# A decoder layer with experts: when rows are zeroed, weights split and sums loaded

### Which function is being tuned?

```python
x = x + attn(layernorm(x), W_Q, b_Q, W_K, b_K, W_V, b_V, W_O, b_O)
x = x + conv(layernorm(x), k, skip, ctx, ctx, 8)      # skip + causal convolution, 8 ranks
h = layernorm(x)
p = softmax(h @ gate_w.T); w, idx = top_k(p, 4); w = w / w.sum()
shared = (silu(g) * u) @ shared_down.T * sigmoid(h @ shared_gate_vec.T)   # 704 wide
sparse = sum over the 4 experts: (silu(g_e) * u_e) @ expert_down[e].T * w_e  # 176 wide
x = x + shared + sparse
```

### What was edited?

Five things. (1) `xs` shrinks from 12 x 3584 rows to 16 x 2048 + 128; it is zeroed in 16 transfers, by quarters of the ranks within each expert, four transfers per group of tokens, the first in the second group's steps and the last in the fourth's, instead of four in the first group and eight in the second; each scatter waits for its own group's. (2) ScalarE makes the weights' high halves at the end of a step of the first group, behind the exponentials, instead of near its start. (3) VectorE's output buffer of the slot loop has four entries instead of three. (4) The three sums are loaded one by one, in the order in which they become complete, in pieces of four sequences; VectorE adds 12 pieces instead of 24. (5) The shared expert's last block (64 of 128 rows) is multiplied as two halves of sequences on two halves of rows, and the gates and ups of `unit(3, 0)` are issued around the last slot's transposition.

```diff
-FILL = 7 * 4 * 128
-ROWS = -(-(EXPERTS * TOKENS + SLOTS * 128) // FILL) * FILL
+ROWS = EXPERTS * TOKENS + 128
+PARTS = 4
-YBUFS = 3
+YBUFS = 4
+SUMS = 3
+LAST_SUMS = [(SLOTS + i) % SUMS for i in range(SUMS)]
...
+def shared_bank(k, i):
+    return (i + (SLOTS if k == GROUPS - 1 else 0)) % 2
...  SyncE
-            def fill(n):
-                rows = rows_dram[n * FILL:(n + 1) * FILL, :].rearrange("(n p r) d -> p n r d", p=128, r=4)
-                sp.dma_start(rows, zeros[:].unsqueeze(1).to_broadcast([128, FILL // 512, 4, XW])).then_inc(zero_filled, 16)
+            def fill(q, part):
+                es = slice(part * EXPERTS // PARTS, (part + 1) * EXPERTS // PARTS)
+                rows = rows_dram[0:EXPERTS * TOKENS, :].rearrange("(e q p r) d -> q p e r d", q=GROUPS, p=128, r=4)[q]
+                sp.dma_start(rows[:, es], zeros[:].unsqueeze(1).to_broadcast([128, EXPERTS // PARTS, 4, XW])).then_inc(zero_filled[q], 16)
...
-                if p >= 4:
-                    if p == 4:
-                        sp.wait_ge(zero_ready, 1)
-                    fill(p - 4)
+                if p == PAIRS - 1:
+                    sp.wait_ge(zero_ready, 1)
+                    sp.dma_start(rows_dram[EXPERTS * TOKENS:ROWS, :], zeros[:, 0, :]).then_inc(zero_filled[0], 16)
...
-                    if g == 1:
-                        fill(p + 4)
+                    if g < GROUPS - 1 and p < PARTS:
+                        fill(g - 1, p)
+                    if g == GROUPS - 1:
+                        fill(g - 1 + p // PARTS, p % PARTS)
...
-            for i in range(YBUFS):
-                sp.wait_ge(y_stored[i], 16 * ((SLOTS - i + YBUFS - 1) // YBUFS))
-
-            for j in range(BATCH // 2):
-                for i in range(YBUFS):
-                    rows = sums_dram[i][j * 256:(j + 1) * 256, :]
-                    sp.dma_start(ys[j][:, i], rows.rearrange("(b p) d -> p b d", b=2)).then_inc(ys_loaded[j], 16)
+            for i in LAST_SUMS:
+                sp.wait_ge(y_stored[i], 16 * len(range(i, SLOTS, SUMS)))
+                for j in range(GROUPS):
+                    rows = sums_dram[i][j * GT:(j + 1) * GT, :]
+                    sp.dma_start(ys[j][:, i], rows.rearrange("(b p) d -> p b d", b=GB)).then_inc(ys_loaded[i][j], 16)
...  TensorE
-                for b in range(GB):
+                for b in (0, 2, 1, 3):
+                    rows = slice(0, 128)
+                    if i == SCH - 1:
+                        rows = slice(128 - SLAST, 128) if b < 2 else slice(0, SLAST)
                     last = nc.tensor.matmul(banks[6 + b // 2][:, (b % 2) * D:(b % 2 + 1) * D],
-                                            hs[n % 2][:, b * 128:(b + 1) * 128], dns[:, i, :],
+                                            hs[n % 2][rows, b * 128:(b + 1) * 128], dns[rows, i, :],
...
-                if s == SLOTS + 1:
-                    unit(GROUPS - 1, 0)
                 if s >= 2:
                     slot_down(s - 2, experts[(s - 2) % 4])
+                if s == SLOTS:
+                    shared_up(GROUPS - 1, 0, ups=False)
                 if 1 <= s <= SLOTS:
                     slot_turn(s - 1)
+                if s == SLOTS:
+                    shared_up(GROUPS - 1, 0, gates=False)
...  ScalarE, step(g, p, live, first)
-                if first and p < PAIRS - 1:
-                    split_hi(2 * p + 2)
-                    split_hi(2 * p + 3)
                 beside_first(g, p, live)
...
                 if live(1):
                     exps(0)
                     exps(1)
+                if first and p < PAIRS - 1:
+                    split_hi(2 * p + 2)
+                    split_hi(2 * p + 3)
...  GpSimd, scatter(g, lo, hi)
                 pool.wait_ge(dest_ready, g + 1)
+                pool.wait_ge(zero_filled[g], 16 * (PARTS + (g == 0)))
...  VectorE, the end
-                if i >= 2:
-                    combine(2 * i - 4)
-                    combine(2 * i - 3)
-            dve.wait_ge(comb_done, YBUFS * BATCH // 2)
+                if 1 <= i <= 4:
+                    for j in range(2):
+                        combine((i - 1) // 2, 2 * ((i - 1) % 2) + j)
+            for j in range(GROUPS):
+                combine(SUMS - 1, j)
+            dve.wait_ge(comb_done, SUMS * GROUPS)
             shared_add(GROUPS - 1)
```

More of the change, by code:

```diff
@@ L63, in decoder @@
     rows_dram = nc.dram_tensor("xs", (ROWS, XW), F32, kind="Internal").ap()
-    sums_dram = [nc.dram_tensor(f"sums{i}", (TOKENS + 128, D), F32, kind="Internal").ap() for i in range(YBUFS)]
+    sums_dram = [nc.dram_tensor(f"sums{i}", (TOKENS + 128, D), F32, kind="Internal").ap() for i in range(SUMS)]
     w_dram = nc.dram_tensor("w_dram", (PAIRS, 2, 128, CH, PW), F32, kind="Internal").ap()
@@ L212, in decoder @@
         gctx = ExitStack()
-        ys = [sb(f"ys{j}", [128, YBUFS, 2, D], c=gctx) for j in range(BATCH // 2)]
+        ys = [sb(f"ys{j}", [128, SUMS, GB, D], c=gctx) for j in range(GROUPS)]
         gctx.close()
@@ L284, in decoder @@
         zero_ready = sem("zero_ready")
-        zero_filled = sem("zero_filled")
+        zero_filled = [sem(f"zero_filled{g}") for g in range(GROUPS)]
         xs_ready, cnt_taken = [sem(n) for n in ("xs_ready", "cnt_taken")]
@@ L329, in decoder @@
         xe_loaded = [sem(f"xe_loaded{i}") for i in range(4)]
-        y_stored = [sem(f"y_stored{i}") for i in range(YBUFS)]
+        y_stored = [sem(f"y_stored{i}") for i in range(SUMS)]
         diag_ready, spread, spread_taken, matched, id_ready = [sem(n) for n in ("diag_ready", "spread", "spread_taken", "matched", "id_ready")]
-        ys_loaded = [sem(f"ys_loaded{j}") for j in range(BATCH // 2)]
+        ys_loaded = [[sem(f"ys_loaded{i}_{j}") for j in range(GROUPS)] for i in range(SUMS)]
         sums_zero = sem("sums_zero")
@@ L408, in _ @@
                     sp.dma_start(w_lo[:, at].bitcast(F32), w_dram[p, 1]).then_inc(w_loaded[at], 16)
-                    if g == 1:
-                        fill(p + 4)
-                    if g == 2 and p < YBUFS:
+                    if g < GROUPS - 1 and p < PARTS:
+                        fill(g - 1, p)
+                    if g == GROUPS - 1:
+                        fill(g - 1 + p // PARTS, p % PARTS)
+                    if g == 2 and p < SUMS:
                         rows = sums_dram[p].rearrange("(n p) d -> p n d", p=128)
@@ L423, in _ @@
             sp.wait_ge(acc_taken, 2 * GROUPS)
+            for g in range(2, GROUPS):
+                sp.wait_ge(zero_filled[g], 16 * PARTS)
             for part in range(4):
@@ L447, in _ @@
                 slot_load(s + 4)
-            for i in range(YBUFS):
-                sp.wait_ge(y_stored[i], 16 * ((SLOTS - i + YBUFS - 1) // YBUFS))
-            for j in range(BATCH // 2):
-                for i in range(YBUFS):
-                    rows = sums_dram[i][j * 256:(j + 1) * 256, :]
-                    sp.dma_start(ys[j][:, i], rows.rearrange("(b p) d -> p b d", b=2)).then_inc(ys_loaded[j], 16)
[L456 to L460, removed]
+            for i in LAST_SUMS:
[4 more added lines that the diff above has]
+            for j in range(GROUPS):
+                sp.wait_ge(comb_done, GROUPS * (SUMS - 1) + j + 1)
+                for half in range(2):
+                    b = GB * j + 2 * half
+                    if j == GROUPS - 1:
+                        sp.wait_ge(acc_added, b + 2)
+                    sp.dma_start(out[:, b:b + 2, :], x[:, b:b + 2, :]).then_inc(stored, 16)
             sp.wait_ge(stored, 16 * BATCH // 2)
@@ L769, in shared_block, with shared_up @@
                                        for c in range(CH)])
-            def shared_up(k, i):
+            def shared_up(k, i, gates=True, ups=True):
                 n, q = k * SCH + i, SHARED_AT[k]
+                at = shared_bank(k, i)
+                if not gates:
+                    pe.wait_ge(eht_taken, SLOTS - 1)
+                    shared_block(SCH - 1 + i, banks[4 + at], q).then_inc(upb_ready, 1)
+                    return
                 if n == 0:
@@ L782, in shared_up @@
                         pe.wait_ge(hm_done, n - 1)
[L783 to L786, removed]
+                if k == GROUPS - 1 and i < 2:
+                    pe.wait_ge(eh_done, SLOTS - 1 + i)
+                shared_block(i if i < SCH - 1 else 2 * (SCH - 1), banks[2 + at], q).then_inc(gate_ready, 1)
+                if k == GROUPS - 1 and i == 1:
                     pe.wait_ge(eht_taken, SLOTS)
-                if i < SCH - 1:
+                if i < SCH - 1 and ups:
                     if n > 1:
                         pe.wait_ge(hm_done, n - 1)
-                    shared_block(SCH - 1 + i, banks[4 + i % 2], q).then_inc(upb_ready, 1)
+                    shared_block(SCH - 1 + i, banks[4 + at], q).then_inc(upb_ready, 1)
             def shared_down(k, i):
@@ L1078, in shared_silu @@
                 if i < SCH - 1:
-                    nc.scalar.activation(sg[n % 2][:], banks[2 + i % 2][:], ACT.Silu).then_inc(sg_done, 1)
```

(33 more changed lines are left out.)

### Where does the old version spend its time?

The page is one execution under the profiler, slowest core; times in us unless marked ns, Lnnn a source line. Parts: engine busy times, 40 slices in busy tenths (PEclk is TensorE's granted clock), DMA queues, the critical chain, the costliest instruction groups (busy, mean ns, idle before and its releaser), DMA issues.

```text
span 1034.6 us, 18294 instructions
## 1 busy us (share of the span) xinstructions
PE 969.4 (94%) x6081; PEld 856.9 (83%) x6081; DVE 726.1 (70%) x1531; ACT 379.6 (37%) x1063; POOL 408.3 (39%) x320
## 2 busy tenths in 40 slices
PE   7688879999999999999999999978999999999996
PEld 6577768888889888898888898866887799999984
DVE  6545758687787788867788876666577666666637
ACT  2334333434323454233344322342253244444420
POOL 1111123134442124465422547404714366666650
PEclk9888889999999999999999999999999999999999
DMA  7776666999704832302323220324141277777759
GB/s 265 271 295 266 248 234 237 408 407 396 278 28 149 295 143 84 118 24 103 145 82 123 83 82 22 119 84 172 53 195 58 75 121 119 118 122 118 121 76 308
DMA packets 67385, 171.89 MB, mean 166 GB/s; under 512 B 6752, under 2 KB 40288, under 8 KB 66144
## 3 DMA queue, kind: packets, MB, share of 16 engines
q1 hardware_dynamic: 52848, 151.69, 40.4%
q0 software_dynamic: 14448, 19.05, 11.2%
HBM read 84.72 MB, written 85.99 MB: 165 GB/s over the span
## 4 chain that ended last, share of the span: by engine, by line
PE 81%; DVE 7%; DMA 4%; issue 3%; ACT 2%; POOL 2%; SPq 0%; DVEq 0%; POOLq 0%; ACTq 0%
PE bank L475 11%; PE bank L477 11%; PE bank L476 11%; PE bank L705 9%; PE bank L555 6%; PE bank L723 5%; PE bank L843 3%; PE bank L845 3%; PE bank L541 3%; PE bank L578 3%; DMA raw<-in_wqkv 3%; PE bank L580 3%; PE bank L579 3%; POOL xs L1185 2%; PE bank L814 2%
## 5 line engine op out<-in xcount | busy, mean ns | idle before, releaser
L1178 POOL TENSOR_TENSOR rot<-turn 128x512 f32<-128x512 f32 x64 | 94.4, 1474 | 323.0 <-DVE rtotal L1336 239.6
L1347 DVE SCALAR_TENSOR_TENSOR turn<-bank,bqk,trig 128x1024 f32<-128x1024 f32 x128 | 162.3, 1279 | 46.4 <-PE bank L477 43.3
L1242 POOL DMA_INDIRECT sums<-ysb,token_at x79 | 123.0, 1557 | 71.8 <-DVE ysb L1713 33.1
L1207 POOL TENSOR_TENSOR kv<-c_t,v_t 128x512 f32<-128x512 f32 x64 | 67.8, 1070 | 137.6 <-PE bank L580 69.0
L705 PE MATMUL bank<-wo,z_t 128*128 128x256 f32 x512 | 116.0, 379 | 0.8 <-ACT z_t L1047 0.8
L475 PE MATMUL bank<-xt_hi,w_hi 128*128 128x512 f32 x256 | 105.3, 411 | 1.7 <-DVE xt_lo L1311 1.7
L705 PEld LDWEIGHTS bank<-wo,z_t 128*128 128x128 f32 x512 | 94.9, 190 | 12.8 <-ACT z_t L1047 1.0
L477 PE MATMUL bank<-xt_hi,w_lo 128*128 128x512 f32 x256 | 100.1, 391 | 0.0
L476 PE MATMUL bank<-xt_lo,w_hi 128*128 128x512 f32 x256 | 99.7, 390 | 0.0
L1013 ACT COPY v<-bank 128x512 f32<-128x512 f32 x64 | 37.5, 586 | 169.3 <-PE bank L477 169.3
L1002 ACT ACTIVATE prob<-prob,negmax 128x128 f32<-128x128 f32 x256 | 99.0, 391 | 0.1
(11 more groups left out here) (181 smaller groups left out, 2314.8 us busy)
## 6 DMA issues: line engine op xcount, KB each, us to landing
xs<-zeros SPq DMA_DIRECT2D x12, 3710.0 KB, 17.5
w_hi<-w_dram SPq DMA_DIRECT2D x24, 768.0 KB, 4.3
w_lo<-w_dram SPq DMA_DIRECT2D x24, 768.0 KB, 7.1
xe_all<-xs SPq DMA_DIRECT2D x79, 132.5 KB, 2.6
sums<-zeros SPq DMA_DIRECT2D x3, 2176.0 KB, 13.6
raw<-in_wqkv SPq DMA_DIRECT2D x16, 384.0 KB, 4.1
w_dram<-w_hi SPq DMA_DIRECT2D x8, 768.0 KB, 6.0
w_dram<-w_lo SPq DMA_DIRECT2D x8, 768.0 KB, 7.4
```

Source lines behind the costliest of these rows:

```text
L1178: nc.gpsimd.tensor_tensor(rot[m][1][:], turn[m][1], turn[m][2], ALU.add).then_inc(rot_pool, 1)
L1207: nc.gpsimd.tensor_tensor(kv[f % 4][:], c_t[:, :, ch].unsqueeze(3).to_broadcast(wide), v_t[:, :, ch].unsqueeze(2).to_broadcast(wide), ALU. ...
L1242: nc.gpsimd.indirect_dma_start(sums_dram[s % YBUFS], bass.IndirectOffsetOnAxis(ap=token_at[:, s:s + 1], axis=0), ysb[s % YBUFS][:], None, ...
L1347: last = nc.vector.scalar_tensor_tensor(turn_all[m][:, 2 * i:2 * i + 2, :], qk_bank[2 * m + i][:].unsqueeze(1).to_broadcast([128, 2, GT]), ...
```

### How fast was the old version?

| what | value |
|---|---|
| median of 3 runs | 1035.49 us (1034.7 to 1037.56) |
| profiled execution: time / span | 1036.45 / 1034.6 us |
| busy: TensorE, VectorE, GpSimd, ScalarE | 94%, 70%, 39%, 37% |
| 50 to 95 us: TensorE busy, granted clock | 36.11 of 45 us, 0.88 |
| 200 to 260 us: TensorE busy, granted clock, transfers | 59.98 of 60 us, 1.00, 403 GB/s |
| 560 to 640 us: the same | 80.00 of 80 us, 1.00, 74 GB/s |
| 960 to 1035 us: TensorE busy, VectorE busy | 63.88, 45.13 of 75 us |
| matmul of 256 columns with `w_hi`, `xt_lo`, mean | 301 ns |
| transfers `xs<-zeros` | 12 of 3710.0 KB |

### What did the forecast say?

The prediction took the kernel as bound by TensorE, which itself waits in the first group of batches. Its terms summed as 1035.5 - 34 - 5 - 1 + 2 = 997.5, forecast as 998 us, range 988 to 1012.

### What happened to the run time?

New time over old: 0.9526, so faster.

| | before | changed |
|---|---|---|
| median | 1035.84 us (1034.7 to 1037.56, 4 runs) | 986.89 us (985.64 to 987.97, 4 runs) |
| profiled span | 1034.6 us | 983.8 us |

The ratio is 0.9526, 95% interval 0.9505 to 0.9546. The kernel became 49 us faster; 998 us had been forecast, with a range of 988 to 1012.

The account below looks back on a forecast made before the run.

Parts of the forecast that it names:

- ScalarE's splits wait for raw weights and hold the copy that TensorE needs: First group of batches: ScalarE's early splits wait for raw weights and delay the probabilities' copy; TensorE loses 24.7 us in five waits.
- Steps of 23.8 us should shrink to about 17.5: First group, splits behind the exponentials: five steps gain 6.3 us each, step 1 some 3 us, 34 us together.
- Two us per step because matmuls behind a wait run at half clock: First group: after the waits a 256-column matmul takes 0.41 us instead of 301 ns, estimated 2 us more per step.
- Zeroing in later groups costs 2 us: Zeroing moved to later groups: transfers in the third and fourth have room but scatters may meet them; 2 us taken off.
- the other outcome that the prediction named: Zeroing collides with scatters and holds GpSimd's rotations, 4 to 5 us in each of ten later steps: 1042 us; slower 0.03.
- The end gives 5 us: End of the kernel: loads sum by sum start VectorE's additions near 1006 instead of 1014, paced by TensorE's shared blocks; 5 us.
- The shared expert's last block in pairs of 64 rows saves 1 us at most: Shared expert's last block: the 64-row pairs save 1 us at most.
- The fourth output buffer gives nothing: Slot loop: it is bound by TensorE, so a fourth output buffer gives nothing.

### Why was the prediction wrong in its size and right in its mechanism?

The main cause of the measured 49 us is the order of ScalarE's program in the first group of sequences. With nothing moved but the two splits of the weights, from near the start of a step to behind the exponentials, the kernel took 992.33 us against 1034.63, and its step 0 to step 6 took 95.9 us against 137.7. With the splits put back in the changed kernel it took 1025.82 us, and the same stretch 134.2 us. The prediction had this cause; what failed is the size of its main term, 34 us for the first group, which measured 41.6. (A step's length is counted from the first rotation on VectorE of the step before to its own.)

- **ScalarE's splits wait for raw weights and hold the copy that TensorE needs: right.** Before, TensorE waited five times, 24.7 us in all, for the copy of the transposed probabilities; in the changed kernel none of these waits is left, and with the splits put back there were five again, 23.7 us.
- **Steps of 23.8 us should shrink to about 17.5, five times, and step 1 by 3 us, 34 us in all: this is the term that was mis-sized.** It measured 41.6 us. One step's length was given to five, though they differ. They lasted 23.3, 23.9, 23.8, 25.0 and 26.2 us and became 15.1, 16.9, 16.9, 17.9 and 17.1: 38.3 us less in all instead of 31.5, and step 1 gave 3.5 instead of 3 (41.8 together, of which 0.2 went because step 0 came later). Step 2 has no output projection yet (108 matmuls against 123), so it fell lower than the others. Step 6 was the longest: its copy kept TensorE waiting for 6.42 us, its split had waited 7.66. Right behind step 5's rotation VectorE's product with the probabilities ran for 2.83 us instead of 0.68 while GpSimd added a bias in 2.68 us, and the low halves, hence the next raw load, came later by that. The changed kernel has the same slow product (2.84 us), and its step 6 takes 17.1 us all the same.
- **Two us per step because matmuls behind a wait run at half clock: somewhat low.** Over steps 3 to 6 the granted clock was 0.86 before and 1.00 after, at equal numbers of matmuls, and TensorE's busy time fell from 77.88 to 67.53 us, 2.6 us per step. The Trainium skill, in "TensorE: Matmul & The Clock Gate", section "HAM oscillation — how this bites in real kernels", describes a loop in which each wait for a load throttles the array, so that the next tile begins cold; by this rule a removed wait gives back more than itself, and the trace agrees over those four steps: 19.75 us of idle time went and 10.35 us of busy time with it.
- **Zeroing in later groups costs 2 us: wrong, it cost nothing that can be seen.** The steps of the third and fourth group are as long as before (within 0.02 us) or shorter, so the other outcome that the prediction named, zeroing that collides with the scatters, holds up GpSimd and costs 4 to 5 us in each of ten steps, did not come. In the first group it made no difference either: with the zeroing left there and the splits late, four steps took 68.80 us at 364 GB/s; with it moved away, 68.80 us at 179 GB/s. By the transfers' sizes 34.1 MB are zeroed, not 35 as the prediction had it; nothing hangs on that.
- **Nothing was forecast for the steps behind the first group, and they gave 3 us.** One step in the third group and one in the fourth took 23.6 us and now 22.1, because each had a stretch of 3.4 us at half clock which the changed kernel lacks. A third such stretch, near 816 us before, is gone as well: with only the splits moved it is gone too, and the stretch from the fourth group's last step to the first slot's output took 159.6 us instead of 160.9, 1.3 us less. That these 4.3 us belong to the change is not shown; they may be luck, as the granted clock varies between executions of one kernel: over twelve of the kernel before, the shortest, 1030.27 us, had 0.974 and the longest, 1037.83 us, 0.964.
- **The end gives 5 us: mechanism right, size 3.5 us.** The additions were expected to start near 1006 us instead of 1014, 8 us sooner. But 1014 was a later addition of the chain: the first one had started at 1011.73. They began 4.8 us after the last slot's output instead of 10.5, so 5.7 us sooner, and from there TensorE's shared blocks set the pace, and the last four additions (4.63 us) stand behind the last of them. The 12 additions took 14.2 us in all, where 16 had been expected, and the 24 took 16.9. With the sums' loads and their additions alone changed the end took 29.4 us against 33.4, and the kernel 1031.05 us against 1034.63.
- **The shared expert's last block in pairs of 64 rows saves 1 us at most: about right.** The block's eight matmul records took 1.14 us where they had taken 1.89, and in the first quarter TensorE's next matmul came 0.5 us sooner. In the kernel with the splits put back, which has all three stretches at half clock, 1.1 us were gained between the fourth group and the slot loop, where three of the four quarters run. No run had the pairs alone.
- **The fourth output buffer gives nothing: agrees.** The slot loop took 177.1 us with it against 177.4 before, and 177.0 us in a kernel that kept three buffers and had only the sums' loads changed.

The forecast terms came to 38 us net (34 + 5 + 1 - 2), and the spans differ by 50.8: 41.6 in the first group, 3.0 and about 1.3 for three half-clock stretches that are gone, about 1.2 before the slot loop, put down to the last blocks, 0.3 in it, 3.5 at the end.

### What carries over to other kernels?

An engine that works in order should not meet an instruction that waits for a transfer ahead of one that another engine needs soon: put it behind, as late as its own result allows. To size such a change, read every repetition of the stall and the length of each step, not one of them, and count TensorE's half-clock time behind each wait as part of its price. DMA engines that are 0.94 busy are no sign of a bound as long as no engine waits for a transfer: the four steps took 68.80 us at a share of 0.94 and at 0.48.

### What did the hardware show that was not expected?

Stretches of 3.4 us at half clock occur also where TensorE is busy without a break. One step of the third group and one of the fourth, each as a window (its length, busy time and instructions of TensorE's matmuls and weight loads, VectorE, ScalarE, GpSimd, granted clock, share of the DMA engines, GB/s): first of the kernel before, then of the changed kernel, then of the kernel with only the splits moved.

```profile
387.50:411.10 23.60, 23.60 (x157) 20.73 (x157) 18.93 (x50) 9.27 (x26) 8.16 (x7) 0.93 0.26 90
552.00:575.60 23.60, 23.60 (x156) 20.70 (x157) 18.91 (x50) 9.27 (x26) 8.15 (x7) 0.93 0.25 90
```

```profile
345.90:368.00 22.10, 22.10 (x157) 19.21 (x157) 18.85 (x49) 9.27 (x26) 8.16 (x7) 1.00 0.28 96
508.90:531.00 22.10, 22.10 (x156) 19.21 (x157) 18.85 (x50) 9.27 (x26) 8.16 (x7) 1.00 0.75 272
```

```profile
344.30:367.90 23.60, 23.60 (x157) 20.71 (x157) 18.91 (x50) 9.27 (x26) 8.15 (x7) 0.93 0.26 90
508.70:530.90 22.20, 22.20 (x157) 19.31 (x157) 18.96 (x51) 9.27 (x26) 8.16 (x7) 1.00 0.27 96
```

The instructions are the same and TensorE is busy in all of the time, yet a stretch costs about 1.5 us. The kernels whose splits stand near the start of a step have both stretches (near 389 and 553 us before) and a third one at the start of the slot loop, near 816 us; there TensorE had been idle for 2.1 us just before. The kernel with only the splits moved has the first alone, the changed kernel none of the three. But the changed kernel has one that the others lack, while TensorE is busy. The same stretch of work before, then in the changed kernel, then that kernel's 3.4 us alone:

```profile
771.00:792.00 21.00, 19.86 (x106) 16.54 (x105) 14.28 (x50) 10.77 (x16) 4.41 (x5) 1.00 0.07 25
```

```profile
726.30:747.30 21.00, 20.50 (x107) 17.06 (x106) 14.87 (x51) 10.20 (x16) 4.85 (x5) 0.92 0.07 26
731.30:734.70 3.40, 3.40 (x10) 2.67 (x9) 3.04 (x21) 0.00 (x0) 0.00 (x0) 0.50 0.00 0
```

It cost next to nothing, as TensorE before had to wait there for VectorE: the matmuls that started at 771.70 and 788.52 us before started at 726.42 and 743.24, each 45.28 us earlier. Each of these kernels was profiled once, and what starts a stretch is open.

Matmuls on different halves of the rows ran beside each other. The last block of the first shared quarter, in the kernel before and in the changed one:

```profile
756.66 1.89 PE L804 MATMUL bank<-dns,hs 128*128 128x256 f32 x8
```

```profile
712.13 1.14 PE L824 MATMUL bank<-dns,hs 64*128 64x256 f32 x8
```

The Trainium skill says in "TensorEngine Tiling (Array Packing)", section "Key Properties", that different tiles can load weights and multiply in parallel; the trace agrees: the first matmul of each half starts at 712.13 us, where with 128 rows the second starts 0.21 us behind the first, and eight records with 64 rows take 1.14 us instead of 1.89.
